# Earlier moments of the third row and earlier bias additions in the start-up of a fused neighbourhood-attention kernel

## What was changed

The third row's moments and root (g = 2) stand three steps sooner and its two norms two steps sooner; transposes and products stay. The bias addition stands at steps 5, 7 and 13 for the first three rows instead of 14, 15 and 16. The projection bias is loaded right behind the value bias and counted by the same semaphore, `d_bv`, so that the first addition no longer waits for all the small weight loads (`d_rest`).

```diff
@@ order_ab
         q0 = LEAD + NJ * (g - 2) - 2 if g > 1 else 3 * g
-        put(q0, rests="q_mom", n=g)
-        put(q0 + 1, rests="q_mom q_root", n=g, half=1)
-        put(q0 + 2, rests="q_norm", n=g)
-        put(q0 + 3, rests="q_norm", n=g, half=1)
-        put(max(q0 + 4, LEAD + 3 + g if g < 3 else 0), rests="q_pre", n=g)
+        early = 3 if g == 2 else 0
+        put(q0 - early, rests="q_mom", n=g)
+        put(q0 + 1 - early, rests="q_mom q_root", n=g, half=1)
+        put(q0 + 2 - early + early // 3, rests="q_norm", n=g)
+        put(q0 + 3 - early + early // 3, rests="q_norm", n=g, half=1)
+        put(5 if g == 0 else q0 + 4, rests="q_pre", n=g)
@@ load_columns
         e.dma_start(self.rowb[:, 0, :], row_of(D["b_qkv"][256:384])).then_inc(S["d_bv"], 16)
+        e.dma_start(self.rowb[:, 1, :], row_of(D["b_proj"])).then_inc(S["d_bv"], 16)
...
-        for i, a in enumerate((D["b_proj"], D["b_fc2"], D["bq"], D["bk"], D["bv"])):
-            e.dma_start(self.rowb[:, 1 + i, :], row_of(a)).then_inc(S["d_rest"], 16)
+        for i, a in enumerate((D["b_fc2"], D["bq"], D["bk"], D["bv"])):
+            e.dma_start(self.rowb[:, 2 + i, :], row_of(a)).then_inc(S["d_rest"], 16)
@@ vector, q_vadd
                 if n == 0:
-                    v.wait_ge(S["d_bv"], 16)
+                    v.wait_ge(S["d_bv"], 32)
@@ gpsimd, q_pre
                 if n == 0:
-                    q.wait_ge(S["d_rest"], self.n_rest)
+                    q.wait_ge(S["d_bv"], 32)
@@
-    n_rest = 16 * (2 + 1 + 1 + 5 + 3 + 3)
+    n_rest = 16 * (2 + 1 + 1 + 4 + 3 + 3)
```

## What the kernel has to compute

```python
# layer 0, on x of 4 x 56 x 56 x 128, 4 heads, windows of 7 x 7
xn = layernorm(x) * ln1_w + ln1_b
q, k, v = split(xn @ w_qkv + b_qkv)              # q scaled by 32**-0.5
attn = softmax(q . windows(pad(k)) + rpb)        # 49 keys for each pixel
x = x + (sum(attn * windows(pad(v))) @ w_proj + b_proj)
x = x + gelu((layernorm(x) * ln2_w + ln2_b) @ w_fc1 + b_fc1) @ w_fc2 + b_fc2
# layer 1, on t = x as 4 x 3136 tokens
t = t + q * sum(k * v)                           # q, k, v from layernorm(t)
t = t + spectral_filter(layernorm(t))            # 16 long filters by FFT, 2 signs, and 3 taps
```

## Baseline

| | |
|---|---|
| time, median of 3 runs | 1777.75 us (1775.99 to 1778.63) |
| profiled execution: time, span | 1775.76 us, 1774.4 us |
| granted TensorE clock, mean | 0.978 |
| PE busy | 1672.2 us (94%) |
| DVE busy | 1321.6 us (74%) |
| ACT busy | 1217.6 us (69%) |
| POOL busy | 744.1 us (42%) |

### Its profile

One profiled execution on the slowest core, in us unless ns is written; L12 is line 12 of the kernel. 1 busy time (PEld: TensorE's weight loads), 2 busy tenths in 40 slices (PEclk: granted clock), 3 DMA queues, 4 the chain that ended last, 5 costly groups with the idle time before them and its releaser, 6 DMA issues.

```text
span 1774.4 us, 76274 instructions
## 1 busy us (share of the span) xinstructions
PE 1672.2 (94%) x32219; PEld 1343.5 (76%) x32219; DVE 1321.6 (74%) x3860; ACT 1217.6 (69%) x2691; POOL 744.1 (42%) x979
## 2 busy tenths in 40 slices
PE   5899999999999989897999999999999999999997
PEld 3566676666676766697788888888888888888674
DVE  2677778888876866688567777777777777776886
ACT  5788887887877756454767777777777677775232
POOL 6544555656554544121224443434543344531011
PEclk8899999999999998998999999999999999999998
DMA  4432332343332322367613333343333333335874
GB/s 120 118 83 76 98 92 79 90 106 99 88 104 75 91 77 56 102 213 248 211 40 81 69 83 64 70 88 80 70 75 75 71 86 75 75 69 145 192 156 73
DMA packets 278980, 175.90 MB, mean 99 GB/s; under 512 B 92083, under 2 KB 272481, under 8 KB 277043
## 3 DMA queue, kind: packets, MB, share of 16 engines
q1 hardware_dynamic: 263968, 151.00, 30.7%
q0 software_dynamic: 12288, 19.63, 7.9%
q10 hardware_dynamic: 2384, 0.40, 0.2%
HBM read 100.41 MB, written 83.46 MB: 104 GB/s over the span
## 4 chain that ended last, share of the span: by engine, by line
PE 72%; DVE 12%; issue 5%; POOL 4%; ACT 4%; DMA 2%; SPq 1%; DVEq 0%; POOLq 0%; ACTq 0%
PE banks L1402 21%; PE banks L1380 11%; PE banks L1383 10%; PE banks L409 6%; DVE zone L611 4%; PE banks L403 3%; PE banks L1688 3%; PE banks L1701 3%; PE banks L368 2%; PE banks L358 2%; PE banks L416 2%; PE banks L382 2%; DVE st L598 1%; PE banks L456 1%; DVE W L653 1%
## 5 line engine op out<-in xcount | busy, mean ns | idle before, releaser
L1442 DVE COPY Gm<-banks 128x448 f32<-128x448 f32 x896 | 549.3, 637 | 184.5 <-PE banks L1380 106.6
L1421 ACT ACTIVATE Gm<-banks 128x448 f32<-128x448 f32 x896 | 516.5, 626 | 213.8 <-PE banks L1380 152.3
L1402 PE MATMUL banks<-Gm,U 128*32 128x128 f32 x12544 | 515.3, 275 | 7.3 <-POOL U L1497 6.1
L1402 PEld LDWEIGHTS banks<-Gm,U 128*32 128x32 f32 x12544 | 337.3, 110 | 49.7 <-issue 44.4
L1383 PE MATMUL banks<-V,zone 118*32 118x224 bf16 x7040 | 294.3, 260 | 3.9 <-issue 3.9
L873 POOL TENSOR_TENSOR W<-W,mx 128x280 f32<-128x280 f32 x196 | 130.6, 666 | 224.2 <-DVE mx L660 222.8
L1380 PE MATMUL banks<-V,zone 118*128 118x224 bf16 x1824 | 215.2, 260 | 0.9 <-ACT qT L1207 0.5
L1517 POOL DMA_DIRECT2D Yd<-Zd x102 | 79.0, 774 | 296.2 <-DMA Yd<-Zd 270.8
L1383 PEld LDWEIGHTS banks<-V,zone 118*32 118x32 bf16 x7040 | 193.6, 96 | 6.0 <-issue 4.9
L1380 PEld LDWEIGHTS banks<-V,zone 118*128 118x128 bf16 x1824 | 155.7, 98 | 49.0 <-issue 40.2
L523 ACT ACTIVATE W<-W,mx 128x140 f32<-128x140 f32 x392 | 156.2, 402 | 0.3
(11 more groups left out here) (192 smaller groups left out, 2617.6 us busy)
## 6 DMA issues: line engine op xcount, KB each, us to landing
W<-Vd SPq DMA_DIRECT2D x392, 49.0 KB
Yd<-YS SPq DMA_DIRECT2D x28, 448.0 KB, 4.8
Zd<-YS SPq DMA_DIRECT2D x56, 224.0 KB, 3.3
UL<-Ud SPq DMA_DIRECT2D x27, 448.0 KB, 4.6
Yd<-Zd POOLq DMA_DIRECT2D x95, 112.0 KB, 3.3
YL<-Yd SPq DMA_DIRECT2D x40, 196.0 KB
zone<-Mbf SPq DMA_DIRECT2D x28, 256.0 KB
Vd<-W SPq DMA_DIRECT2D x56, 112.0 KB
```

The lines of the kernel that those rows point to most:

```text
L1402: ins = e.matmul(p[32 * x:32 * x + 32, :], self.U7[(2 * P + ch) % 3][:, sl, 8 * (3 - q):8 * (3 - q) + 32], self.Gm[:, par, r:r + 2, :], st ...
L1421: e.activation(dst, src, ACT.Copy).then_inc(S["gm_act"], 1)
L1442: v.tensor_copy(dst, src).then_inc(S["gm_dve"], 1)
```

## Timing with the edit

New time over old: 0.9978, so close to no change.

With the change the kernel takes 1773.66 us (median of 14 runs, 1770.06 to 1777.55) against 1777.67 us (14 runs, 1775.85 to 1780.14). The ratio is 0.9978, 95% interval 0.9970 to 0.9986: 4.0 us faster, between 2.5 and 5.3 us.

What follows compares the result with a forecast made beforehand. It took an engine-to-engine chain in fixed order to bound the first 40 us. Gains of 3.5 - 0.5 = 3.0 us plus 0.4 us gave 1777.75 - 3.4 = 1774.35 us; predicted 1774.4, range 1770.8 to 1778.2.

Steps and rivals of the forecast that it cites:

- The chain passes from engine to engine in a fixed order: First 40 us: a chain passing between engines in fixed order sets the pace, neither TensorE nor bandwidth.
- The first exponential comes some 3.5 us sooner: Third row: root done before 21.47 us, norm ends about 23.1, so the first exponential, at 26.76 before, comes 3.5 us sooner.
- The load wait of GpSimd has to go: Before the norm of probabilities at 32.40 us: GpSimd's 2.60 us load wait and 1.27 us addition go; gain overlaps earlier exponentials.
- only 0.5 us is lost on TensorE's fixed steps: Third row's products, at granted clock 0.54, keep their length; this cuts the first gain from 3.5 to 3.0 us.
- Two additions moved out of GpSimd's dense stretch: Two bias additions of 1.27 us each leave GpSimd's dense stretch, adding 0.4 us to the gain.
- The window loads leave room for roughly this shift: First window loads, issued at 28.50 us, wait for stores; with about 3 us of landing they allow roughly this shift, no more.
- Later steps shift along: Rest of the kernel: later steps hang on the order and shift along, taking 1777.75 us down by 3.4 us.

## Looking back

### Why the prediction was right, and where a step missed

All traces side by side; the last three columns are the starts of the second tile's transposes and of the norms of probabilities of the fifth and the twentieth tile, in us. The clock is TensorE's granted clock, half clock its lower level, a lead is counted from the first trace of the kernel before, and the whole change has two parts: the third row's moments, root and norm earlier, and the bias additions earlier with their load wait taken away.

| kernel | clock, 25 to 32 us | transposes | fifth | twentieth |
|---|---|---|---|---|
| before | 0.54 | 33.97 | 38.73 | 83.01 |
| before, second trace | 0.63 | 34.48 | 39.49 | 83.02 |
| third row's norm earlier, alone | 0.76 | 32.50 | 38.10 | 81.62 |
| bias part alone | 0.56 | 33.72 | 38.37 | 82.64 |
| bias part, TensorE kept busy | 1.00 | 31.99 | 36.64 | 79.75 |
| whole change, second trace | 0.54 | 32.27 | 37.27 | 80.78 |
| whole change | 1.00 | 29.62 | 34.27 | 78.09 |
| whole change, additions late | 1.00 | 29.55 | 34.20 | 81.58 |

The main cause: two waits in the first 35 us were taken away, both ahead of the second tile's transposes. One was ScalarE's wait of 3.73 us for the third row's root, which held the first exponential until 26.76 us. The other was GpSimd's wait of 2.60 us for the last weight load, until 31.18 us, ahead of a bias addition that needs only one small load of that group. The fairest pair of traces is the second one of each kernel, since in both the third row's Q and K products ran at half clock throughout (1.83 and 1.70 us): there the whole change brings the second tile's transposes 2.21 us forward (34.48 to 32.27) and the twentieth tile 2.24 us (83.02 to 80.78).

The twentieth tile is the better place for the shares, since the two traces of the kernel before are 0.01 us apart there and 0.76 us at the fifth. The third row's norm alone is worth 1.39 us there, the bias part alone 0.37 us, and both together 2.23 us at half clock. So the norm has the larger part. The two together give 0.5 us more than the sum of the single ones, but from one trace each, with unlike half-clock stretches, and the times show no such excess: the ratios of 0.9986 (norm alone) and 0.9995 (bias part alone) multiply to 0.9981, against 0.9978 and 0.9980 measured for the whole. That the second wait comes to the fore once the first is gone is seen directly: with the norm alone TensorE stood 1.65 us for GpSimd.

1. The chain passes from engine to engine in a fixed order, and TensorE does not set the pace: right for the order, and for the pace only where the clock was granted in full. In the kernel with the norm alone GpSimd idled 4.96 us in front of an addition, and TensorE stood for the norm of probabilities that came behind it. The Trainium skill, PSUM — Partial Sum Buffer, section "Engine vs sequencer instructions", says that the queues of ScalarE, VectorE and GpSimd are strictly first in, first out; by that, the trace agrees. At half clock TensorE did set the pace: in the second trace of the whole change it went without a wait from the third row's products at 26.44 to the second tile's transposes at 32.27 us, and was busy for 6.74 of the 7 us from 25 to 32.

2. The first exponential comes some 3.5 us sooner: right, 4.06 us in one trace of the whole change (26.76 to 22.70) and 3.80 in the other (22.96).

3. The load wait of GpSimd has to go as well: right in kind. With it left in place, the lead at the twentieth tile was 1.39 instead of 2.23 us, so its removal was worth 0.84 us on top of the earlier norm.

4. Of the 3.5 us, only 0.5 us is lost on TensorE's fixed steps, the third row's products at half clock: this step missed, in both executions. In one the clock was granted in full, the products took 0.99 and 0.92 us, and nothing was lost: 4.06 us at the first exponential became 4.35 at the second tile's transposes. In the other they took 1.83 and 1.70 us, and 3.80 us at the first exponential became 1.70 us at the transposes (3.65 and 2.21 us against the second trace of the kernel before), a loss of 1.4 to 2.1 us where the sum had 0.5. So the clock was no constant of the stretch. Between the two executions it was worth 32.27 - 29.62 = 2.65 us at the transposes, and 1.73 us between the bias part alone and the same with TensorE kept busy. The Trainium skill, TensorE: Matmul & The Clock Gate, Part 1, calls the clock's first ramp "run-variable", as it depends on where the clock gate's own rhythm stands when the kernel begins. It says so of the ramp; the half clock here began at 24.6 us, behind a stretch at the full clock, and it too came in one execution and not in the other.

5. Two additions moved out of GpSimd's dense stretch give 0.4 us more: not borne out. Put back to their old places, with the long wait gone, the additions cost nothing up to the fifth tile (34.20 against 34.27 us). In the kernel before they stood closely behind the late load, each with a norm of probabilities behind it, and these norms came 1.84 us apart (32.40, 34.24, 36.08 us).

6. The window loads leave room for roughly this shift: not contradicted. In the trace with the full clock they were issued at 27.47 instead of 28.50 us, and the second output product waited 0.17 us for one, at a lead above 4 us. In the trace at half clock they were issued at 28.44 us. With the additions late and the same lead no output product waited for a load up to 34 us.

7. Later steps shift along: right from the twentieth tile to the one at 693 us, where the lead was 4.9 to 5.2 us in the trace with the full clock. At the end of that trace it was 2.7 us, after stretches of half clock that were longer in the kernel after.

The forecast of 1774.4 us lay 0.7 us from the measured 1773.66, and that closeness is in part luck. The sum said 3.4 us, with a loss of 0.5 us that was nothing or 1.4 to 2.1 us, and a gain of 0.4 us for the additions that did not exist. At half clock, the case that it described, the traces give 2.2 us. The kernel's time fell by 4.0 us (2.5 to 5.3), and in a second group of runs by 3.6 us (0.9 to 6.2, ratio 0.9980).

What makes up the difference between 2.2 and 4.0 us stays open. The clock is a candidate: all three traces of the old order of the norm (without the filling transposes) had 6.8 us at half clock around the third row's products, and the four traces of the new order had none, none, 3.4 and 6.8 us. Seven traces are too few to call this a rate. The mean granted clock of whole runs gives no clear answer: it was 0.9788 in 14 runs and 0.9792 in 12 runs of the whole change, and 0.9785 in 35 and 0.9773 in 17 runs of the kernel before. Against the clock stands the kernel that kept TensorE busy: it had the highest mean clock of all, 0.9803, and was no faster than the kernel before (1779.32 us against 1776.34 in the same group of runs).

### What to carry to other kernels

Where engines take their work in one fixed order, look for all waits that end within a few microseconds of each other ahead of the same consumer, and price them one by one and together: here the earlier norm was worth 1.39 us, the bias part 0.37 and both 2.23 us at the twentieth tile. An addition that waits for a group of loads, of which it needs one, is best given a semaphore that does not count the others; where it then stood changed nothing up to the fifth tile here. When a difference of 0.2% is explained from two traces, compare the granted clock of the stretch first, and take a second trace of both kernels: two traces of the same program differed by 3.0 us at the fifth tile, more than the change of order did. Compare at a late event too: at the fifth tile the two traces of the kernel before were 0.76 us apart, and at the twentieth 0.01 us.

### What the runs showed of the hardware

The same program had a granted clock of 1.00 in one execution and of 0.54 in another between 25 and 32 us, and at the lower level its second tile's transposes came 2.65 us later. TensorE had done nearly the same work before: between 22 and 24.2 us it waited 0.87 and then 0.69 us in both executions, and only in one of them the clock then fell, at 24.6 us. The same four transposes of the first tile took 1.06 us there at the lower level and 0.60 us at the higher one.

Seventeen short transposes of the identity matrix, put where TensorE waited between 21.7 and 26 us, went with a clock of 1.00 in the stretch behind them and brought the next events 1.73 us forward in the trace. One trace does not show that they caused it, though the mean clock of 12 runs, 0.9803 against 0.9787 without them, points that way. The whole kernel gained nothing (1779.32 us against 1776.34 for the kernel before, ratio 1.0008, 0.9995 to 1.0020): the lead of 3.26 us at the twentieth tile was 0.64 us at the 35th.
